# Edge sums of a graph attention: the parts of a round worked one round late, the column cast on ScalarE, the loops written out

### What does this kernel compute?

```python
q = enc @ wq                                   # 512 x 32
k = enc @ wk
scores = jnp.einsum('bid,bjd->bij', q, k) / jnp.sqrt(jnp.float32(WQK_DIM))
data = scores[0]
contrib = adj_vals * data[adj_rows, adj_cols]  # 16384 edges
A_raw = jax.ops.segment_sum(contrib, adj_rows, num_segments=n)
alpha = jax.nn.softmax(A_raw)
```

### Which lines change?

The column cast moves from VectorE to ScalarE, with two buffers; the minimum with 511 that the cast applied becomes a first operation of each comparison. On VectorE, round r's comparisons and round r - 1's chain are interleaved. One `tensor_reduce` adds the three parts in place of a copy and two additions. TensorE takes round r before it adds up round r - 1. The two matmuls of zeros that opened and closed the sum in `sum_ps` go; the first and the last addition open and close it. The loops of two rounds a turn become 16 rounds written out, and the first two loads of column numbers wait for nothing.

```diff
-            cols = s.sb("cols", [P, ROUND * P], F16)
+            cols = s.sb("cols", [P, 2, ROUND * P], F16)
...
             @block.sync
-                with sp.Fori(0, ROUNDS // 2) as i:
-                    for k in range(2):
-                        sp.wait_ge(cols_ready, i * 2 + k + 1)
-                        ...
+                for r in range(ROUNDS):
+                    if r >= 2:
+                        sp.wait_ge(cols_ready, r - 1)
+                    a = D["L0_attn_b_adj_cols"][r * ROUND * P:(r + 1) * ROUND * P]
+                    sp.dma_start(edge_cols[:, r % 2, :], a[None, :].to_broadcast([P, ROUND * P])).then_inc(cols_loaded[r % 2], 16)
...
             @block.tensor
-                nc.tensor.matmul(sum_ps[0:3 * QK_DIM, :], nothing[:], blank[:], start=True, stop=False)
...
-                nc.tensor.matmul(sum_ps[0:3 * QK_DIM, :], nothing[:], blank[:], start=False, stop=True).then_inc(total, 1)
+                def take(r):
+                    pe.wait_ge(at_col_ready, r + 1)
+                    if r:
+                        pe.wait_ge(taken_read, r)
...
+                def add_up(r):
+                    pe.wait_ge(at_row_ready, r + 1)
+                    pe.wait_ge(parts_ready, r + 1)
...
+                for r in range(ROUNDS):
+                    take(r)
+                    if r:
+                        add_up(r - 1)
+                add_up(ROUNDS - 1)
...
             @block.scalar
+                for r in range(ROUNDS):
+                    act.wait_ge(cols_loaded[r % 2], 16 * (r // 2 + 1))
+                    if r >= 2:
+                        act.wait_ge(at_col_ready, r - 1)
+                    nc.scalar.activation(cols[:, r % 2], edge_cols[:, r % 2, :], ACT.Copy).then_inc(cols_ready, 1)
...
             @block.vector
-                        nc.vector.tensor_scalar(cols[:], edge_cols[:, k, :], float(T - 1), None, ALU.min).then_inc(cols_ready, 1)
-                            ins = nc.vector.tensor_scalar(at_col[:, k, c, :], cols[:], K["index"][:, c:c + 1], None, ALU.is_equal)
-                        n.then(nc.vector.tensor_copy(taken[:], part(0)))
-                        n.then(nc.vector.tensor_tensor(taken[:], taken[:], part(1), ALU.add))
-                        n.then(nc.vector.tensor_tensor(taken[:], taken[:], part(2), ALU.add))
...
+                def mark_cols(r, c):
+                    ins = nc.vector.tensor_scalar(at_col[:, r % 2, c, :], cols[:, r % 2], float(T - 1), K["index"][:, c:c + 1], ALU.min, ALU.is_equal)
...
+                for r in range(ROUNDS + 1):
+                    new, old = r < ROUNDS, r > 0
+                    if new:
+                        dve.wait_ge(cols_ready, r + 1)
+                        if r >= 2:
+                            dve.wait_ge(take_ready, r - 1)
+                        mark_cols(r, 0)
+                    if old:
+                        dve.wait_ge(take_ready, r)
+                        nc.vector.tensor_reduce(taken[:], take_ps[:].rearrange("p a b n -> p (a b) n")[:, :, 0:3 * QK_DIM].rearrange("p e (s d) -> p e d s", s=3), AX.X, ALU.add).then_inc(taken_read, 1)
+                        o = parts[:, (r - 1) % 2]
+                    if new:
+                        mark_cols(r, 1)
+                        mark_cols(r, 2)
+                    if old:
+                        dve.wait_ge(taken_read, r)
+                        val = vals_t[:, (r - 1) * ROUND:r * ROUND][:, :, None].to_broadcast([P, ROUND, QK_DIM])
+                        nc.vector.tensor_tensor(taken[:], taken[:], val, ALU.mult).then_inc(step, 1)
+                        n.n += 1
+                    if new:
+                        mark_cols(r, 3)
+                        if r >= 2:
+                            dve.wait_ge(summed, r - 1)
+                    if old:
+                        dve.wait_ge(step, n.before + n.n)
+                        nc.vector.tensor_copy(o[:, :, 0, :], taken[:]).then_inc(step, 1)
+                        n.n += 1
+                    if new:
+                        mark_rows(r, 0, 2)
...
```

More of the change, by code:

```diff
@@ L1163, in landmark_attention @@
             parts = s.sb("parts", [P, 2, ROUND, 3, QK_DIM], BF16)
-            nothing, blank = s.sb("nothing", [P, 3 * QK_DIM], BF16), s.sb("blank", [P, T], BF16)
             turn_ps, take_ps, sum_ps = s.ps("turn_ps", [P, 2, P]), s.ps("take_ps", [P, 2, ROUND // 2, P]), s.ps("sum_ps", [P, T])
-            rows_ready, turned, prepared, cols_ready, at_col_ready, at_row_ready, take_ready, taken_read, parts_ready, summed, step, total = (
-                s.sem(n) for n in ("rows_ready", "turned", "prepared", "cols_ready", "at_col_ready", "at_row_ready", "take_ready", "taken_read", "parts_ready", "summed", "step", "total"))
+            rows_ready, turned, cols_ready, at_col_ready, at_row_ready, take_ready, taken_read, parts_ready, summed, step, total = (
+                s.sem(n) for n in ("rows_ready", "turned", "cols_ready", "at_col_ready", "at_row_ready", "take_ready", "taken_read", "parts_ready", "summed", "step", "total"))
             cols_loaded = [s.sem(f"cols_loaded{k}") for k in range(2)]
@@ L1173, in _ @@
             def _(sp):
-                with sp.Fori(0, ROUNDS // 2) as i:
-                    for k in range(2):
-                        sp.wait_ge(cols_ready, i * 2 + k + 1)
-                        a = D["L0_attn_b_adj_cols"][bass.ds((i * 2 + k) * (ROUND * P), ROUND * P)]
-                        sp.dma_start(edge_cols[:, k, :], a[None, :].to_broadcast([P, ROUND * P])).then_inc(cols_loaded[k], 16)
+                for r in range(ROUNDS):
[3 more added lines that the diff above has]
+                    sp.dma_start(edge_cols[:, r % 2, :], a[None, :].to_broadcast([P, ROUND * P])).then_inc(cols_loaded[r % 2], 16)
             @block.tensor
@@ L1184, in _ @@
                 nc.tensor.transpose(turn_ps[:, 1, :], edge_vals[:], K["ident"]).then_inc(turned, 1)
-                pe.wait_ge(prepared, 1)
-                nc.tensor.matmul(sum_ps[0:3 * QK_DIM, :], nothing[:], blank[:], start=True, stop=False)
[L1187 to L1202, removed]
@@ L1203, in _ @@
-                nc.tensor.matmul(sum_ps[0:3 * QK_DIM, :], nothing[:], blank[:], start=False, stop=True).then_inc(total, 1)
+                def take(r):
+                    pe.wait_ge(at_col_ready, r + 1)
+                    if r:
+                        pe.wait_ge(taken_read, r)
+                    for e in range(ROUND):
+                        for c in range(QT):
+                            ins = nc.tensor.matmul(take_ps[:, e // 4, e % 4, 0:3 * QK_DIM], at_col[:, r % 2, c, e * P:(e + 1) * P],
+                                                   keys[:, c].rearrange("p s d -> p (s d)"), start=(c == 0), stop=(c == QT - 1))
+                    ins.then_inc(take_ready, 1)
@@ new lines, in add_up @@
+                def add_up(r):
+                    pe.wait_ge(at_row_ready, r + 1)
+                    pe.wait_ge(parts_ready, r + 1)
+                    for e in range(ROUND):
+                        ins = nc.tensor.matmul(sum_ps[0:3 * QK_DIM, :], parts[:, r % 2, e].rearrange("p s d -> p (s d)"), at_row[:, r % 2, e, :],
+                                               start=(r == 0 and e == 0), stop=(r == ROUNDS - 1 and e == ROUND - 1))
+                    ins.then_inc(summed, 1)
+                for r in range(ROUNDS):
+                    take(r)
+                    if r:
+                        add_up(r - 1)
@@ L1205, in _ @@
+                add_up(ROUNDS - 1)
             @block.scalar
             def _(act):
-                act.wait_ge(total, 1)
+                for r in range(ROUNDS):
[3 more added lines that the diff above has]
+                    nc.scalar.activation(cols[:, r % 2], edge_cols[:, r % 2, :], ACT.Copy).then_inc(cols_ready, 1)
+                act.wait_ge(summed, ROUNDS)
                 nc.scalar.activation(gathered[:], sum_ps[0:3 * QK_DIM, :], ACT.Copy)
@@ L1211, in _ @@
             def _(dve):
-                n = Steps(dve, step)
                 nc.vector.tensor_copy(rows_f[:], edge_rows[:]).then_inc(rows_ready, 1)
                 for c in range(QT):
[L1215 to L1218, removed]
+                    nc.vector.tensor_scalar(count[:, c * P:(c + 1) * P], K["count"], float(c * P), None, ALU.add).then_inc(step, 1)
@@ L1219, in _ @@
                 dve.wait_ge(turned, 1)
[L1220 to L1230, removed]
-                        nc.vector.tensor_scalar(cols[:], edge_cols[:, k, :], float(T - 1), None, ALU.min).then_inc(cols_ready, 1)
-                        dve.wait_ge(cols_ready, r + 3)
-                        dve.wait_ge(summed, r + 1)
-                        for c in range(QT):
-                            ins = nc.vector.tensor_scalar(at_col[:, k, c, :], cols[:], K["index"][:, c:c + 1], None, ALU.is_equal)
+                nc.vector.tensor_copy(rows_t[:], turn_ps[:, 0, :]).then_inc(step, 1)
@@ L1237, in _, with mark_rows @@
```

(38 more changed lines are left out.)

### Where does the old version spend its time?

How to read it: one execution, slowest core, us unless ns; L and a number is a source line. 1 busy time by engine, 2 the same in 40 slices (tenths; PEclk the granted TensorE clock), 3 DMA queues, 4 the chain that set the end, 5 groups by cost and what they waited for, 6 DMA issues and landing times. The chain is left out here.

```text
span 2908.1 us, 49908 instructions
## 1 busy us (share of the span) xinstructions
PE 2029.8 (70%) x17461; PEld 1395.8 (48%) x17461; DVE 1775.8 (61%) x3469; ACT 1350.9 (46%) x2103; POOL 796.3 (27%) x510
## 2 busy tenths in 40 slices
PE   0476659956755656992677677777657798989868
PEld 0244349943533445991344444444434455555545
DVE  2566633344278443336799999999944666666643
ACT  1111115432100223541799999999932244444441
POOL 0100037140000007343477766777500200000000
PEclk7688759986877557995899999998868799999989
DMA  7000013220011002321000000000010000000001
GB/s 208 1 0 0 0 33 111 64 66 29 0 61 55 0 1 86 91 76 50 14 8 8 10 8 9 8 8 10 2 20 0 10 9 9 9 9 9 9 10 29
DMA packets 146295, 82.97 MB, mean 29 GB/s; under 512 B 80025, under 2 KB 136226, under 8 KB 145698
## 3 DMA queue, kind: packets, MB, share of 16 engines
q1 hardware_dynamic: 137890, 63.40, 8.4%
q0 software_dynamic: 8192, 16.79, 2.0%
HBM read 46.97 MB, written 29.29 MB: 26 GB/s over the span
## 5 line engine op out<-in xcount | busy, mean ns | idle before, releaser
L1788 POOL TENSOR_TENSOR hyp_log_u<-hyp_log_u,hyp_log_e 128x1024 f32<-128x1024 f32 x144 | 340.4, 2364 | 221.8 <-ACT hyp_log_u L1730 218.4
L511 POOL DMA_INDIRECT sent<-all_xn,moe_place x128 | 126.0, 984 | 815.1 <-DVE moe_place L674 776.7
L2715 DVE TENSOR_REDUCE dot_least<-dot_q_ps 128x1 f32<-128x128 f32 (+3 forms) x512 | 243.1, 489 | 150.2 <-PE dot_q_ps L2535 144.1
L621 ACT ACTIVATE moe_h<-moe_h_ps,all_b 128x128 f32<-128x128 f32 x680 | 194.2, 368 | 211.8 <-PE moe_h_ps L565 211.7
L1877 DVE COPY_PREDICATED hyp_dist<-hyp_near,hyp_log_u 128x1024 f32<-128x1024 uint16 x144 | 268.2, 1862 | 0.0
L2670 ACT ACTIVATE dot_weights<-dot_k_ps 128x1024 f32<-128x1024 f32 x160 | 163.8, 1024 | 124.6 <-PE dot_k_ps L2565 121.9
L1590 PE MATMUL hyp_e_ps<-hyp_nq_marked,hyp_nk 128*128 128x64 bf16 (+3 forms) x768 | 154.5, 264 | 74.6 <-ACT hyp_log_e L1724 27.9
L1600 PE MATMUL hyp_n_ps<-hyp_nq_plain,hyp_nk 128*128 128x64 bf16 (+3 forms) x768 | 115.9, 261 | 128.3 <-DVE hyp_dist L1872 128.3
L1846 DVE TENSOR_SCALAR_CACHE_REDUCE hyp_near<-hyp_e_ps 128x1024 bf16<-128x1024 f32 x144 | 175.9, 1222 | 32.6 <-PE hyp_e_ps L1591 23.9
L565 PE MATMUL moe_h_ps<-moe_xt,moe_up_weights 128*128 128x128 f32 x1360 | 185.4, 281 | 7.1 <-DVE moe_xt L700 6.5
L1872 DVE SCALAR_TENSOR_TENSOR hyp_dist<-hyp_n_ps,hyp_half_curve,hyp_log_e 128x1024 f32<-128x1024 f32 x144 | 184.3, 1280 | 1.7 <-ACT hyp_log_u L1730 1.7
(11 more groups left out here) (474 smaller groups left out, 4910.1 us busy)
## 6 DMA issues: line engine op xcount, KB each, us to landing
moe_xs<-sent SPq DMA_DIRECT2D x38, 256.0 KB, 3.2
returned<-moe_ys SPq DMA_DIRECT2D x38, 256.0 KB, 2.4
nys_edge_cols<-in_L_attn_b_adj_cols SPq DMA_DIRECT2D x16, 512.0 KB, 3.6
dot_ks<-dot_kraw SPq DMA_DIRECT2D x128, 32.0 KB, 1.9
sent<-in_x SPq DMA_DIRECT2D x4, 736.0 KB
sent<-in_x SPq DMA_DIRECT2D x2, 1248.0 KB
all_W<-in_L_ffn_W SPq DMA_DIRECT2D x1, 2048.0 KB
sent<-all_xn,moe_place POOLq DMA_INDIRECT x128, 2.2
```

What stands on the lines that cost most here:

```text
L621: ins = nc.scalar.activation(h[:, n % 3, j, :], h_ps[:, n % 2, j, :], ACT.Relu, bias=W["b1"][:, bass.ds(e * HC + j, 1)])
L1788: nc.gpsimd.tensor_tensor(a, a, log_e2[:, t % 2], ALU.add).then_inc(sum_done, 1)
L2715: nc.vector.tensor_reduce(least[:, G % 2, i, j:j + 1], o[:, 0:(i + 1) * P], AX.X, ALU.max, negate=True).then_inc(max_done, 1)
```

### How long did it take before?

| | us |
|---|---|
| time, median of 3 runs | 2902.27 (2901.2 to 2907.19) |
| the profiled execution | 2910.25, span 2908.1 |
| edge stage, 817 to 959 us of the span | 142 |
| in it: PE busy, DVE busy, ACT busy | 78.91, 120.75, 0.59 |
| in it: granted clock of TensorE | 0.76 |
| starts of the first and the last of the 16 column casts | 816.9, 946.9 |

### What happened to the run time?

New time over old: 0.9857, so faster.

The changed kernel took 2859.72 us, median of five runs (2856.75 to 2872.36), against 2906.12 for the kernel before, run with it. The ratio is 0.9857 with a 95% interval of 0.9835 to 0.988, that is 35 to 48 us less. The profiled execution took 2872.36 us (span 2870.5) and was the longest of the five: it reached the edge stage 10.7 us later than the one before had, by code that the change does not touch. So the stage is compared by itself, from the cast of the row numbers, its first instruction, to the first instruction of the stage behind it. That was 148.60 us (810.64 to 959.24) and is 105.41 (821.33 to 926.74): 43.2 us less.

What follows compares the result with a forecast made beforehand. The prediction took VectorE to bound each round of the edge stage. It summed 15 rounds by 2.1 us (32), 1.5 from earlier loads and 1.5 from the last round to 35 saved: 2867 us, range 2858 to 2882.

Steps and rivals of the forecast that it cites:

- VectorE sets the round: Edge stage, 16 rounds of 8.66 us: VectorE bounds each round, while TensorE is busy only about 4.9 us of it.
- cast leaves VectorE: Column cast in each VectorE round: on ScalarE, idle time there pays for it, so 0.82 us goes.
- wait for the taking: VectorE's wait after the row comparisons for TensorE's taking: 0.25 us a round goes, as the taking has most of a round.
- three passes to one reduction: VectorE's chain: three passes over the taken parts, 1.38 us, become one reduction of 0.95, so 0.4 a round goes.
- loops written out: Edge stage loop: writing it out loses some 0.2 us of loop overhead a round.
- links that no longer follow one another: VectorE's chain: five remaining links follow comparisons that do not depend on them; start-up overlaps, about 0.3 us a round gone.
- The added minimum: Rival, column comparisons: the minimum slows each from 0.48 to 1.2 us, adding 47 us, near 2914; slower given 0.03.
- The reduction: VectorE's chain: one reduction of 768 elements takes 0.95 us by size, since 1024 took 1.225.
- Start and end: Ends of the edge stage: about 1.5 us saved by earlier loads, 1.5 by a last round with a shorter chain.

### Why was the prediction right, and where its terms were not?

The time lies in the predicted range (2858 to 2882, likeliest 2867; measured 2859.72), and the direction and most of the mechanism were right. The edge stage lost 43.2 us, where the prediction had 35. The main cause of the measured outcome: VectorE's sequence of a round became shorter and was freed of TensorE at once, so a round fell from 8.66 to 5.96 us. From the first column comparison to the end of the last row comparison, the 16 rounds account for 39.9 of the 43.2 us. That the time lies in the range, near its lower end, is in part luck. The medians lie 46.4 us apart, and the prediction had subtracted its 35 from 2902.27, where the kernel before took 2906.12 when run beside the changed one. From 2902.27 the 46.4 us would have led to 2855.9, just below the range, and the ratio of 0.9857 to 2860.8, just inside it.

*"VectorE sets the round."* True of the kernel after: with the cast put back on VectorE the stage took 10.7 us more, and with TensorE's taking done twice the steady rounds did not move. So a round of after could be added up from VectorE's rows alone, as the prediction did. Of the kernel before it was only half true, and this is the step that failed. There TensorE's adding up and the taking behind it, 4.6 to 5.0 us after each chain, ended later than the 4.6 us of cast and comparisons that VectorE did beside them. The prediction had read the 59.9 us that TensorE stood idle ahead of its adding up as a sign of slack; it was the time of the chain (16 times 3.74 us), and the other half of a loop between two engines. Two runs on the old order show what that loop does to a saving: writing out the loops took 0.27 us a round from VectorE's work and 0.9 us from the stage; taking the cast off as well took 0.73 a round, about 11.7 us, and 4.1 from the stage. In five successive rounds of that run taking the cast off changed nothing (8.24 to 9.53 us each, within 0.01 of those with the cast). Where VectorE works one round late the loop is gone: its waiting for the taking fell from 8.0 us to 0.3.

The prediction added up what a round would lose from five terms, in us:

| term | predicted | measured | by |
|---|---|---|---|
| cast leaves VectorE | 0.82 | 0.73 | cast put back |
| wait for the taking | 0.25 | 0.52 | waits of the kernel before, 15 rounds |
| three passes to one reduction | 0.4 | 0.38 | three passes put back |
| loops written out | 0.2 | 0.27 | loops written out alone |
| links that no longer follow one another | 0.3 | 0.80 | what is left of 2.70; chain in one block gives 0.63 of it |
| sum | 1.97, taken as 2.1 | 2.70 | 8.66 less 5.96 |

The prediction's terms add up to 1.97 and a round of 6.69, not to the 2.1 and 6.55 that it went on with; over 15 rounds this slip is worth 2 us. The cast and the loops come out right together, 1.02 predicted and 1.00 measured: 0.10 of the cast's 0.82 went with the loops, whose 0.2 the prediction had taken from no row. Two terms were mis-sized. The wait of 0.25 was read from one round, and that was a round whose taking ran at the high clock; where it ran at the low clock VectorE waited 0.5, in the first rounds up to 1.4. The gaps were taken as 0.3 for the five links. In the changed kernel a product takes 0.34 us from start to start with a comparison behind it; in the kernel that keeps the chain in one block it takes 0.46, as its own successor waits for it. A cast takes 0.20 and 0.33. With the chain put into one block, nothing else changed, a round took 6.59 us instead of 5.96. Of the 0.17 that this leaves of the 0.80, 0.11 stood ahead of the product: in the kernel before with its loops written out it started 0.57 us after the third pass, and other such links took 0.46. The Trainium skill, page "VectorE: DVE Perf Modes", section "The DRAIN you can't avoid", says of eight copies in a row that a semaphore after each cost nothing extra; here a successor that waited for its forerunner started 0.12 us later than an independent one did, and the measurement decides.

*The added minimum.* The strongest way to the other side was that a second operation would slow the comparison to 1.2 us. It took 0.476 us, against 0.482 with one operation.

*The reduction* was put at 0.95 us by its size, and took 0.948; plain proportion to the 1.225 us of 1024 elements would have given 0.92. The Trainium skill, page "VectorE: DVE Perf Modes", section "The perf-mode tier table", gives `tensor_reduce` a single rate for every kind of operand. The traces agree for the 32-bit operands that they show: 1024 elements took 1.225 us from PSUM and 1.22 from SBUF, 512 took 0.69, and the 768 here 0.95, though they stand 32 apart in groups of three.

*Start and end.* The prediction gave 1.5 us each to loads that start earlier and to a shorter last round. The first comparison starts 5.65 us after the stage does, where it was 7.07: 1.4 less. From the end of the last row comparison to the next stage it is 5.87 where it was 7.78: 1.9 less.

What stays open: each kernel was traced in one execution, and the pattern of TensorE's clock may differ from one to the next. No run takes away the lateness alone. With the loops written out and the cast off in the old order the stage took 143.6 us, 38.2 more than the changed kernel; the chain in one block and the three passes, put back in the new order, account for 17.5 of these, and some 20 us, an estimate from these runs, are left for working one round late and for the start and end. The parts do not add up freely, since the same cast was worth 4.1 or 10.7 us.

### What carries over to other kernels?

Where two engines hand a round back and forth, an engine's idle time in front of the other's result says nothing about who sets the round: follow both branches between two hand-overs, over several rounds, and see which ends last. Once one engine works a round late, the two can work side by side instead of in turn; here the cast counted for 10.7 us in that order, and for 4.1 in the old one. On VectorE, put independent instructions between the links of a chain; here 0.12 us came back for each of five links, 0.63 us of a 6.6 us round.

### What did the runs show of the hardware?

TensorE's granted clock depended on the order of the work. In the kernel before, with one idle stretch of 3.7 us in each round of 8.66, it changed between 1.2 and 2.4 GHz within nearly every round, and the mean was 0.76 of full speed. In the changed kernel, with idle stretches of 1.3 and 1.2 us in each round of 5.96, it rose 18 us into the stage and stayed at the high level up to the stage's end (0.98 in the steady part). With three passes in place of the reduction, and stretches of 1.7 and 1.2 us in rounds of 6.34, it stayed high as well (1.00 from 830 to 910 us). With the cast put back on VectorE, and stretches of 2.05 and 1.2 us in rounds of 6.69, it still fell at times (0.86 from 836 to 920 us), and so it did with the chain in one block, at 2.65 and 0.5 us in rounds of 6.59 (0.91 from 830 to 910 us).

The clock was not on the path of the rounds any more in the changed kernel, but it served the stage behind: from that stage's first instruction to its maximum it took 3.46 us after 4.35, at a clock of 0.75 after 0.50.

Written as loops, the same work cost VectorE 0.27 us more in a round, 8.15 us without its waits, and no instruction of the loop shows in the busy time: the time lies in longer gaps between the same instructions, at the turn, between cast and comparisons, and ahead of the product.
